# The order of VectorE's steps inside the groups of a two-layer graph network kernel

### What does this kernel compute?

```python
h = relu(layernorm(x))                       # x: (16, 512, 128)
x = x + L0(h)     # 8 Euler steps: h += dt*(alph*.5*(adj@h - h) + h@w_eff - h + x0)
h = relu(layernorm(x))
# L1: attention over E = 256 edges (src, dst), 4 heads
Xq, Xv = h @ W_lin.T, h @ W_val.T
e = sum(leaky_relu(Xq[src] + Xq[dst], 0.2) * a) + log(adj[src, dst] + 1e-8)
attn = segment_softmax(e, src)
Y = segment_sum(attn * Xv[dst], src)
x = x + Y @ W_out.T
```

### What was edited?

VectorE's list in `body` is reordered, and ScalarE's last group takes the second weighted half before the fourth middle step. In groups 1 to 3 two normalisation steps of the gathered rows now stand between the low halves of the first and the second power; `x0_low(g, 3)` stands ahead of the fourth block instead of behind it; the four `add_sums` move from among the blocks of batch 2 to behind `leaky(l, 0)`; in the last group `weigh_low(l, 1)` stands ahead of `middle_sum(g, 3)`.

```diff
@@ ScalarE, body
                 weigh(l, 0)
+                if last:
+                    weigh(l, 1)
                 middle(g, 3)
                 if not last:
                     powers(g + 1, 0, 0, 1)
-                weigh(l, 1)
+                    weigh(l, 1)
@@ VectorE, body
                 blocks(g, 0, 2, 4)
-                powers(g, 2, 0, 2)
+                powers(g, 2, 0, 1)
                 row_norm(l, 0)
                 row_norm(l, 1)
+                powers(g, 2, 1, 2)
                 row_norm(l, 2)
                 powers(g, 2, 2, 3)
                 row_norm(l, 3)
@@
                 row_sum(l, 1)
-                blocks(g, 1, 2, 4)
+                blocks(g, 1, 2, 3)
                 x0_low(g, 3)
+                blocks(g, 1, 3, 4)
                 gather(l, 0)
                 gather(l, 1)
                 powers(g, 3, 0, 2)
                 leaky(l, 0)
+                if g > 1:
+                    add_sums(g - 2, 0)
+                    add_sums(g - 2, 1)
                 powers(g, 3, 2, 3)
+                if g > 1:
+                    add_sums(g - 2, 2)
                 gather(l, 2)
                 gather(l, 3)
-                blocks(g, 2, 0, 1)
                 if g > 1:
-                    add_sums(g - 2, 0)
-                blocks(g, 2, 1, 2)
-                if g > 1:
-                    add_sums(g - 2, 1)
-                blocks(g, 2, 2, 3)
+                    add_sums(g - 2, 3)
+                blocks(g, 2, 0, 3)
                 leaky(l, 1)
                 blocks(g, 2, 3, 4)
-                if g > 1:
-                    add_sums(g - 2, 2)
-                    add_sums(g - 2, 3)
@@
                 if last:
                     weigh_low(l, 0)
+                    weigh_low(l, 1)
                     middle_sum(g, 3)
-                    weigh_low(l, 1)
                     middle_low(g, 3)
```

### What did one profiled run look like?

One profiled execution on the slowest core, in us unless ns is written; L12 is line 12 of the kernel. 1 busy time (PEld: TensorE's weight loads), 2 busy tenths in 40 slices (PEclk: granted clock), 3 DMA queues, 4 the chain that ended last, 5 costly groups with the idle time before them and its releaser, 6 DMA issues.

```text
span 432.0 us, 5462 instructions
## 1 busy us (share of the span) xinstructions
PE 400.2 (93%) x1993; PEld 335.2 (78%) x1993; DVE 290.2 (67%) x815; ACT 132.6 (31%) x324; POOL 101.5 (23%) x90
## 2 busy tenths in 40 slices
PE   2999999999999999999999899999998999896746
PEld 2788877989878887887888787888887888894435
DVE  5969684666974684578246946782568467578784
ACT  2442323232231344433123433231234432213221
POOL 4020002205303521052052420520525005033000
PEclk9999999999999999999999999999999999899868
DMA  7800000000013100000340132003402220000202
GB/s 238 302 2 0 0 2 1 2 0 2 1 49 99 48 2 1 2 0 1 112 131 3 37 63 97 0 2 121 123 0 53 47 97 2 0 2 0 98 0 99
DMA packets 15245, 19.83 MB, mean 46 GB/s; under 512 B 1777, under 2 KB 9329, under 8 KB 15218
## 3 DMA queue, kind: packets, MB, share of 16 engines
q1 hardware_dynamic: 12834, 14.10, 9.7%
q0 software_dynamic: 1664, 5.25, 4.7%
q10 hardware_dynamic: 720, 0.13, 0.2%
HBM read 11.08 MB, written 8.39 MB: 45 GB/s over the span
## 4 chain that ended last, share of the span: by engine, by line
PE 81%; DVE 13%; ACT 3%; issue 1%; DMA 1%; ACTq 0%
PE bank L466 24%; PE bank L468 22%; PE bank L467 22%; DVE rows L1140 2%; DVE X L1137 1%; PE bank L697 1%; PE bank L609 1%; DMA lr<-in_d 1%; DVE B2l L1137 1%; PE bank L486 1%; DVE sm L1268 1%; PE bank L539 1%; PE bank L677 1%; PE bank L678 1%; ACT Vh L878 1%
## 5 line engine op out<-in xcount | busy, mean ns | idle before, releaser
L466 PE MATMUL bank<-Zh,Vh 128*128 128x384 f32 x192 | 66.8, 348 | 4.4 <-DVE B2l L1137 4.4
L1137 DVE TENSOR_TENSOR X<-bank,X 128x128 f32<-128x128 f32 (+2 forms) x96 | 35.8, 376 | 51.9 <-ACT B2h L862 29.5
L467 PE MATMUL bank<-Zl,Vh 128*128 128x384 f32 x192 | 64.7, 337 | 0.0
L468 PE MATMUL bank<-Zh,Vl 128*128 128x384 f32 x192 | 64.7, 337 | 0.0
L878 ACT ACTIVATE Vh<-bank 128x512 fp32r<-128x512 f32 x48 | 28.2, 596 | 84.7 <-PE bank L468 84.3
L466 PE MATMUL bank<-MT_hi,x0h 128*128 128x512 f32 x128 | 52.1, 407 | 1.3 <-DVE x0l L1143 1.3
L468 PE MATMUL bank<-MT_hi,x0l 128*128 128x512 f32 x128 | 50.7, 396 | 0.0
L467 PE MATMUL bank<-MT_lo,x0h 128*128 128x512 f32 x128 | 50.7, 396 | 0.0
L1137 DVE TENSOR_TENSOR Vl<-bank,Vh 128x512 fp32r<-128x512 f32 x32 | 22.0, 688 | 42.0 <-ACT Vh L878 42.0
L466 PEld LDWEIGHTS bank<-Zh,Vh 128*128 128x128 f32 x192 | 36.1, 188 | 9.7 <-DVE B2l L1137 8.8
L375 POOL TENSOR_TENSOR X<-X,TB 128x512 f32<-128x512 f32 x16 | 22.7, 1448 | 70.2 <-DVE B2l L1137 70.2
(11 more groups left out here) (292 smaller groups left out, 842.0 us busy)
## 6 DMA issues: line engine op xcount, KB each, us to landing
X<-in_x SPq DMA_DIRECT2D x4, 1024.0 KB, 8.6
x_rows<-X SPq DMA_DIRECT2D x12, 256.0 KB, 2.3
out<-X SPq DMA_DIRECT2D x3, 1024.0 KB, 4.3
A<-in_adj SPq DMA_DIRECT2D x2, 512.0 KB, 4.6
y_rows<-yf SPq DMA_DIRECT2D x2, 512.0 KB
out<-X SPq DMA_DIRECT2D x1, 512.0 KB, 2.8
out<-X SPq DMA_DIRECT2D x2, 256.0 KB, 2.7
rows<-x_rows,gidx POOLq DMA_INDIRECT x12, 3.5
```

Source lines behind the costliest of these rows:

```text
L466: pe.matmul(o, ah, bh, start=start, stop=False)
L467: pe.matmul(o, ah, bl, start=False, stop=False)
L468: return pe.matmul(o, al, bh, start=False, stop=stop)
L1137: return dve.tensor_tensor(o, x_, y_, op)
```

### How long did it take before?

| what | value |
|---|---|
| median of 3 runs | 435.34 us (431.57, 435.34, 435.45) |
| profiled execution, its own time / span | 433.8 us / 432.0 us |
| mean granted TensorE clock | 0.979 of full speed |
| busy: PE / DVE / ACT / POOL | 93% / 67% / 31% / 23% |
| chain that ended last | PE 81%, DVE 13%, ACT 3% |
| VectorE, low halves Vl of the powers 1 and 2 (x32) | 22.0 us busy, 688 ns each, idle 42.0 us before them for ScalarE's Vh |

### Did it help?

The edit saved 2.7% of the run time.

| what | before | after |
|---|---|---|
| median | 433.87 us (431.57 to 435.45) | 421.45 us (420.78 to 422.30) |
| ratio, 95% interval | | 0.9727, 0.9678 to 0.9776 |
| profiled execution, its own time / span | 433.8 / 432.0 us | 421.15 / 419.3 us |
| mean granted clock | 0.979 | 0.987 |

The page of the changed kernel: the same 5,462 instructions in 12.7 us less, a chain that is now 88% TensorE, and a granted clock with two low slices where the kernel before had four.

What follows compares the result with a forecast made beforehand. The prediction took TensorE, busy for 93% of the span, as the bound. Its terms 2.0 + 1.3 + 1.3 + 1.4 = 6.0 us, taken as 5.7 off 435.3, gave 429.6 us, range 426.5 to 433.

Steps and rivals of the forecast that it cites:

- the price of a wait: TensorE's waits naming a VectorE tile: the listed waits are the gain, 7.6 us on B2l, 1.3 on x0l, 1.4 on Gl.
- the clock: TensorE's granted clock, sagging in the last group's slice: perhaps a little more gain if it holds there, no size given.
- That VectorE's order decides TensorE's waits, and that the moved steps fit into its idle time: VectorE's list: reordering wins TensorE's waits on VectorE tiles; behind leaky(0) VectorE idles over 2 us, so the sums fit.
- the normalisations: Three groups: two normalisation steps moved ahead of the middle low half, into idle time, gain 3 x 0.65, 2.0 us.
- x0_low: In front of the last block: moving it there takes the x0l wait away, 1.3 us.
- the sums: Groups 2 and 3, moved behind the softmax: about 1.3 of 1.4 us of waits (1.01 and 0.41) goes.
- the last group's halves: Last group: weighted halves ahead of the fourth middle sum take away the 1.4 us wait on Gl.
- The residue of 0.15 us per group: Behind the row sums in each of three groups: about 0.15 us of the B2l wait stays.
- the 0.3 us kept for new waits: No place named: some of the 6.0 us may come back as new waits, so 5.7 us was taken.
- The way to a slower kernel that was named: Groups 2 and 3: late gathers, TensorE waits 2 to 3 us twice, about 436 us; slower by over 1%: 0.04.

Runs made afterwards that it cites:

- the group edits alone: The whole change without the last group's ScalarE and `weigh_low` edits, against the kernel before: 425.99 us, ratio 0.9854 (0.9813 to 0.9896).

### Why the prediction had the right way and half the size

The main cause of the outcome: TensorE bounds the kernel, and the new order of VectorE takes nine of its waits away, eight in the groups and one behind them. They cost 8.8 us (7.2 and 1.6), where the prediction put 6.0 on them. The profiled span is 12.7 us shorter; beside the 8.8 us of the waits, 3.1 are TensorE's granted clock in the last stage, for which the prediction had no number, and 0.8 came at the start. So two terms of the sum failed: the price of a wait, 2.8 us too low, and the clock, put at nothing. The waits alone, at their measured price, would have given 435.3 - 8.8 = 426.5 us, the lower end of the range. Another 1.5 us of the miss lie in the starting value: the prediction took 5.7 us off a median of three runs, 435.3 us, which was 433.9 with a fourth run and 433.05 and 432.90 in the longer series.

- **That VectorE's order decides TensorE's waits, and that the moved steps fit into its idle time: right.** The waits for x0l and for Gl, low halves that VectorE writes, are gone, and no new one of over 0.25 us came in the groups. In group 1 the low half B2l that TensorE had waited for was ready at 155.30 us instead of 157.29, with 0.8 us of that from the start. The additions moved behind the leaky step found their rows landed: put there alone, VectorE ran them without a wait.
- **The price of a wait: wrong, the first step that failed.** The prediction took the idle time written before the matmul (0.81 us for the low half B2l of a block, 0.43 for the low half x0l of the next batch's input, 1.01 and 0.41 behind the softmax) as the gain, and even took off residues. That figure counts from the end of the matmul ahead, but in the blocks these matmuls last 0.34 us and start 0.17 us apart, so the overlap is lost too, and the restart costs another 0.1. From start to start the wait for B2l in group 1 costs 1.10 us. The Trainium skill, "TensorE: Matmul & The Clock Gate", section "Step-by-step: what each phase is for", has the drain of one matmul overlap the next one; the trace agrees, with 0.34 us of duration at 0.17 us of spacing. Measured: 3.3 us for the normalisations where 2.0 were predicted (put in alone they made those stretches 3.5 us shorter), 2.1 for x0_low (1.3 predicted), 1.8 for the sums (1.3 predicted; alone 1.8), 1.6 for the last group's halves (1.4 predicted). The move of x0_low was not measured alone; the 2.1 us rest on the stretch from the gather to the scores, which took 9.07 to 9.10 us in every profile without that move and 8.39 or 8.40 with it. One wait gave less than its price: the 1.01 us one cost 1.29 from start to start and 1.09 came back; where the other 0.2 us went is not shown. The residue of 0.15 us per group behind the row sums, and the 0.3 us kept for new waits, did not come, but for some 0.3 us in group 3 of one profile.
- **The granted clock, "perhaps a little more": named without a number and so put at nothing, the second step that failed.** In the profile before, the clock was at half for 3.4 us behind the Gl wait and again for 3.4 us in the last stage, 1.57 and 1.54 us of time. With six dummy matmuls put in the gap, the wait as long as before, the first cost went (1.57 us in the profile; the runs gave 1.6 by the medians and 0.9 by the ratio). A single profile does not tell: of the four that kept it, two (the kernel before and the group edits alone) had the low clock behind it, and two (the normalisations alone, the sums alone) had not; all four in which the gap was closed or filled had none. The second low stretch came in all four profiles with the gap and in one of the four without it, a run of the full change. Over all the runs the gap tells. The profiles with both early low stretches had a mean clock of 0.979, those with the second alone 0.982 or 0.983, those with none and an end as before 0.986 or 0.987. In 70 runs that kept the gap (46 of the kernel before, 24 with the group edits, the normalisations or the sums alone) the mean clock never passed 0.983; of 32 runs with the gap closed or filled, 11 had 0.986 or 0.987, among them 3 of the 12 with the dummy matmuls, whose only edit is the filled gap; and 11 of these 12 had 0.982 or more, against 15 of 29 of the kernel before on the same chip. So closing the gap makes the full clock possible, and chance decides the single run.
- **How much of the 12.4 us lasts.** Run again, the whole change took 422.61 us against 432.90, 10.3 us less; its clock was then as before in the median (0.982), though two of the six runs had 0.986. An estimate from these runs: 7.4 us in the groups (measured with the group edits alone), 1.6 us for the Gl wait and about 0.9 us for the clock behind it, as the filled gap gave it by the ratio, 9.9 in all. What the first comparison had beyond that goes with its clock of 0.986 to 0.987 in every one of its four runs, and, in the profiles, with 0.8 us at the start, in code that the change does not touch: that start took 57.8 to 58.9 us over the eight profiles, whatever the edit.
- **The way to a slower kernel that was named, VectorE standing on a gather of the sums that lands late: did not happen.** All four additions of both groups ran without a wait.

What stays open: why the same gap lowers the clock in one profile and not in another. The Trainium skill, "TensorE: Matmul & The Clock Gate", section "What's actually happening", has the clock set by how busy the engine has been recently. The filled gap agrees with that, with 1.0 where the kernel before had 0.5; no run here shows why the same 1.4 us gap came out both ways.

### What carries over to other kernels?

Price a wait of pipelined matmuls from start to start, not by the idle time after the modelled end: here eight short waits, 5.2 us by their rows, were worth 7.2 us. Put VectorE's steps that nobody waits for into the time in which it waits for ScalarE, ahead of nothing that TensorE needs next. And compare the granted clock stretch by stretch before crediting a change with all of its gain: with the same code the profile's span was 419.3 us once and 421.9 us the other time.

### What did the runs show of the hardware?

- A gap of 1.4 us in TensorE's work was followed by 3.4 us at half the clock in two of four profiles. With six matmuls whose result nobody reads in that gap the clock stayed at 1.0 there in the profile, and the kernel was faster by 0.21% (0.04 to 0.39%).
- The low clock at the end was there in every profile. It set in during TensorE's 3.36 us wait for avl, the weighted low half (in the kernel before the wait began at 413.1 us and the clock fell at 413.9), and lasted 10.2 us in seven profiles and 17.1 us in the one with the last group's edit alone, which cost 2.3 us more.
